# A two-layer graph attention kernel: the first loads reordered and made contiguous, the first products started on half a block, the h3 products placed between the first scores, and the norm of W summed over partitions by TensorE

**Trace summary.** One profiled execution on the slowest core, in us unless ns is written; L12 is line 12 of the kernel. 1 busy time (PEld: TensorE's weight loads), 2 busy tenths in 40 slices (PEclk: granted clock), 3 DMA queues, 4 the chain that ended last, 5 costly groups with the idle time before them and its releaser, 6 DMA issues.

```text
span 394.9 us, 14299 instructions; the slowest of 8 cores (390.8 to 394.9 us)
## 1 busy us (share of the span) xinstructions
PE 371.4 (94%) x6229; PEld 308.3 (78%) x6229; DVE 330.3 (84%) x774; ACT 298.0 (75%) x375; POOL 36.6 (9%) x50
## 2 busy tenths in 40 slices
PE   7797889999999999999999989899999999999991
PEld 7664656876677667766776678899999999999991
DVE  1479498688786996887989977799989999999985
ACT  2427667686678576877897896799999999998143
POOL 0030000001010010010100112000000000000022
PEclk9999999999999999999999999999999999999996
DMA  7947569789588795895897455035003300200014
GB/s 181 292 105 256 158 148 296 226 217 265 153 246 210 183 222 162 182 295 162 227 220 194 83 108 115 32 111 165 3 5 110 59 3 6 57 5 3 5 66 152
DMA packets 51241, 56.18 MB, mean 142 GB/s; under 512 B 35485, under 2 KB 40810, under 8 KB 50794
## 3 DMA queue, kind: packets, MB, share of 16 engines
q1 hardware_dynamic: 50746, 53.66, 50.8%
q0 software_dynamic: 432, 1.60, 2.1%
HBM read 43.12 MB, written 2.14 MB: 115 GB/s over the span
## 4 chain that ended last, share of the span: by engine, by line
PE 42%; DVE 29%; ACT 14%; issue 10%; DMA 3%; POOL 1%; SPq 0%; POOLq 0%; DVEq 0%; ACTq 0%
PE e_ps L392 16%; ACT masks L1271 10%; DVE masks L1374 6%; DVE masks L1372 6%; PE out_ps L447 6%; PE out_ps L439 6%; PE out_ps L440 5%; DMA q<-w2T 3%; PE x_ps L468 3%; PE pT_ps L425 3%; PE y_ps L375 2%; DVE values L1429 2%; DVE sums L1460 1%; DVE x_all L1490 1%; DVE x_all L1483 1%
## 5 line engine op out<-in xcount | busy, mean ns | idle before, releaser
L1175 PE MATMUL acc<-v,masks 128*128 128x65 f16 x4096 | 129.6, 193 | 2.3 <-issue 2.1
L1175 PEld LDWEIGHTS acc<-v,masks 128*128 128x128 fp8e4 x4096 | 128.6, 97 | 2.8 <-issue 2.6
L1271 ACT ACTIVATE masks<-probs,d_huge 128x2048 fp8e4<-128x2048 f32 (+1 forms) x61 | 104.2, 1793 | 0.0
L439 PE MATMUL out_ps<-h_hi,pT_hi 128*128 128x257 f16 x256 | 59.8, 274 | 0.9 <-ACT gat L601 0.9
L440 PE MATMUL out_ps<-h_lo,pT_hi 128*128 128x256 f16 x256 | 59.6, 273 | 0.0
L392 PE MATMUL e_ps<-xT_hi,y_hi 128*128 128x512 f16 x128 | 48.5, 379 | 2.4 <-DVE y_lo L715 1.5
L392 PE MATMUL e_ps<-xT_hi,y_lo 128*128 128x512 f16 x128 | 48.5, 379 | 0.0
L392 PE MATMUL e_ps<-xT_lo,y_hi 128*128 128x512 f16 x128 | 48.5, 379 | 0.0
L1372 DVE SCALAR_TENSOR_TENSOR masks<-masks,adjT 128x512 int32<-128x512 int32 (+1 forms) x80 | 46.2, 577 | 1.3 <-ACT masks L1271 1.2
L1374 DVE TENSOR_TENSOR masks<-masks,adjT 128x512 int32<-128x512 int32 (+1 forms) x80 | 46.1, 577 | 0.0
L593 ACT ACTIVATE pT_hi<-pT_ps 128x512 f16<-128x512 f16 x64 | 37.9, 593 | 9.2 <-PE pT_ps L425 9.1
(11 more groups left out here) (151 smaller groups left out, 538.5 us busy)
## 6 DMA issues: line engine op xcount, KB each, us to landing
adj_in<-adj SPq DMA_DIRECT2D x32, 512.0 KB, 5.1
adjT_in<-adj_turned SPq DMA_DIRECT2D x32, 512.0 KB, 5.2
probs<-s_rows SPq DMA_DIRECT2D x3, 1024.0 KB, 5.8
probs<-xT SPq DMA_DIRECT2D x4, 512.0 KB, 11.7
x_all<-x SPq DMA_DIRECT2D x4, 512.0 KB, 7.1
out<-x_all SPq DMA_DIRECT2D x16, 128.0 KB, 2.0
v<-values POOLq DMA_DIRECT2D x3, 520.0 KB, 5.4
q<-w SPq DMA_DIRECT2D x2, 256.0 KB, 7.8
```

What stands on the lines that cost most here:

```text
L439: nc.tensor.matmul(out_ps[:, 0:C + 1], w_hi, h3_hi[:, j, :], start=(j == 0), stop=False)
L1175: ins = nc.tensor.matmul(into, weights, v[:, h % 2, l, j, m], start=(first and unit == m == l == 0), stop=True, skip_group_check=True)
L1271: nc.scalar.activation(masks[:, slot(NT * h + j), 0, cols], s_row, ACT.Relu, bias=d_huge[:, h, j:j + 1], scale=HUGE, saturate=False).then_ ...
```

**Starting point.**

- median of 3 runs: 399.99 us (396.1 to 447.74)
- profiled execution, span of the slowest core: 394.9 us
- profiled execution, spans of the eight cores: 390.8 to 394.9 us
- TensorE matmuls busy: 371.4 us, 94%
- VectorE busy: 330.3 us, 84%
- ScalarE busy: 298.0 us, 75%
- GpSimd busy: 36.6 us, 9%
- mean granted clock, this core: 0.992

**Task.**

```python
# layer 0
h1, h2, h3 = x @ W1, x @ W2, x @ W3
e = leaky_relu(h1 @ h2.T, 0.2)
e = where(adj > 0, e, -1e12)
x = layernorm(x + relu(softmax(e) @ h3))
# layer 1, H = 4 heads of D = 64
q = (x @ W).reshape(N, H, D)
e = leaky_relu(q @ a[:D] + (q @ a[D:]).T)          # per head
e = where(adj > 0, e, -9e15)
x = layernorm(x + elu(softmax(e) @ q))
```

**Change tried.** The host lays out every input by partition, and W1 and W2 come as one tensor. The weights of A are loaded first, then the first block of xT, then W3; W and a are loaded after the edges of tile 1. TensorE runs 50 warm-up matmuls instead of 110, makes A and the first y before any h3, and puts the h3 units 0 to 3 between the four score banks of tile 0. The first block of xT is split in two halves, of which the first y needs only the first. ScalarE instead of VectorE writes the high part of W3. The logit columns come from a product over all heads and a reduction instead of one instruction for each head, and they and the squares of W stand behind the splits of tile 1. The sum of squares over partitions is a matmul with ones, followed by a copy and the same power as before, one tile later.

```diff
@@ -123,11 +122,14 @@
         q_rows = q.rearrange("p t h e -> p t (h e)")
-        w1T_in, w2T_in = q_rows[:, 0:KC, 0:C], q_rows[:, KC:2 * KC, 0:C]
-        w3_in, w_in = q_rows[:, 2 * KC:3 * KC, 0:C], q_rows[:, 3 * KC:4 * KC, 0:C]
-        a_rows = q_rows[:, 4 * KC, 0:2 * D].rearrange("p (s d) -> p s d", s=2)
-        products = q_rows[:, 4 * KC + 1:7 * KC + 1, 0:C].rearrange("p (c s) d -> p c s d", c=KC)
-        w_ext = q.rearrange("p t h e -> p (t h e)")[:, 0:KC * (C + 2 * H)].rearrange("p (k e) -> p k e", k=KC)
+        flat = q.rearrange("p t h e -> p (t h e)")
+        w12_in = flat[:, 0:2 * KC * C].rearrange("p (w k c) -> p w k c", w=2, k=KC)
+        w1T_in, w2T_in = w12_in[:, 0], w12_in[:, 1]
+        w3_in = flat[:, 2 * KC * C:3 * KC * C].rearrange("p (k c) -> p k c", k=KC)
+        w_in = flat[:, 3 * KC * C:4 * KC * C].rearrange("p (k c) -> p k c", k=KC)
+        a_rows = flat[:, 4 * KC * C:4 * KC * C + 2 * D].rearrange("p (s d) -> p s d", s=2)
+        products = flat[:, 5 * KC * C:7 * KC * C].rearrange("p (s k c) -> p s k c", s=2, k=KC)
+        w_ext = flat[:, 0:KC * (C + 2 * H)].rearrange("p (k e) -> p k e", k=KC)
         xT_in = probs[:].rearrange("p s n -> p (s n)").rearrange("p (b c n) -> p b c n", b=NB, c=KC)
@@ -226,17 +231,17 @@
-            for b in range(NB):
-                sp.dma_start(xT_in[:, b], xT[:, b * BANK:(b + 1) * BANK].rearrange("(k p) n -> p k n", p=P)
-                             ).then_inc(xT_loaded[b], 16)
-                if b == 0:
-                    sp.dma_start(w3_in, W3.rearrange("(k p) d -> p k d", p=P)).then_inc(w3_loaded, 16)
-                    for dst, src in ((w1T_in, w1T), (w2T_in, w2T)):
-                        sp.dma_start(dst, src.rearrange("(k p) c -> p k c", p=P)).then_inc(w12_loaded, 16)
+            def load_xT(b):
+                sp.dma_start(xT_in[:, b], xT[b]).then_inc(xT_loaded[b], 16)
+            sp.dma_start(w12_in, w12).then_inc(w12_loaded, 16)
+            load_xT(0)
+            sp.dma_start(w3_in, W3).then_inc(w3_loaded, 16)
+            for b in range(1, NB):
+                load_xT(b)
             for half in range(2):
                 load_edges(0, half)
-            sp.dma_start(w_in, W.rearrange("(k p) d -> p k d", p=P)).then_inc(w_loaded, 16)
-            sp.dma_start(a_rows.rearrange("p s d -> p (s d)"), a.partition_broadcast(P)).then_inc(w_loaded, 16)
             def load_turned_edges(n):
                 j, half = divmod(n, 2)
                 if n > 1:
@@ -269,13 +274,14 @@
             def load_x(quarter):
                 tiles = slice(quarter * NT // 4, (quarter + 1) * NT // 4)
-                sp.dma_start(x_all[:, tiles], x[tiles.start * P:tiles.stop * P].rearrange("(t p) c -> p t c", p=P)
-                             ).then_inc(x_loaded[quarter], 16)
+                sp.dma_start(x_all[:, tiles], x[:, tiles]).then_inc(x_loaded[quarter], 16)
             load_turned_edges(0)
...
                 load_edges(1, half)
+            sp.dma_start(w_in, W).then_inc(w_loaded, 16)
+            sp.dma_start(a_rows.rearrange("p s d -> p (s d)"), a.partition_broadcast(P)).then_inc(w_loaded, 16)
             load_x(0)
@@ -323,9 +329,6 @@
-            pool.wait_ge(norm_full, 1)
-            nc.gpsimd.partition_all_reduce(square_sum[:, 1:2], square_sum[:, 0:1], P,
-                                           bass.bass_isa.ReduceOp.add).then_inc(square_sum_full, 1)
             pool.wait_ge(square_sum_full, 1)
@@ -364,8 +367,11 @@
                     pe.wait_ge(a_lo_full, 1)
+                    pe.wait_ge(xT_first_lo, 1)
                 else:
                     pe.wait_ge(y_lo_full, block_)
+                if block_ == 2:
+                    pe.wait_ge(square_sum_full, 1)
                 if block_ > S_PART_AT[0] // YT + 1:
@@ -398,6 +404,7 @@
                     pe.wait_ge(w3_hi_full, 1)
+                    pe.wait_ge(w3_lo_full, 1)
                 pe.wait_ge(xT_lo_full[2 * unit * P // BANK], 1)
@@ -406,8 +413,6 @@
                     for xt, w in ((xT_hi, w3_hi), (xT_lo, w3_hi), (xT_hi, w3_lo)):
-                        if unit == m == 0 and w is w3_lo:
-                            pe.wait_ge(w3_lo_full, 1)
                         for k in range(KC):
@@ -470,6 +475,13 @@
+            def spread_norm():
+                pe.wait_ge(norm_full, 1)
+                pe.wait_ge(ones_made, 1)
+                pe.wait_ge(y_lo_full, 2)
+                nc.tensor.matmul(y_ps[:, 0:1], st.ones[:], square_sum[:, 0:1], start=True, stop=True).then_inc(norm_spread, 1)
             def turn_s_part(part):
@@ -486,26 +498,23 @@
             pe.wait_ge(ident16_ready, 1)
-            keep_warm(110)
+            keep_warm(50)
+            make_a()
+            make_y(0)
             make_h3(0)
-            make_a()
+            make_e(0, 0)
             make_h3(1)
-            make_y(0)
+            make_e(0, 1)
             make_h3(2)
+            make_e(0, 2)
             make_h3(3)
-            make_e(0, 0)
-            make_e(0, 1)
-            make_e(0, 2)
-            make_h3(4)
             make_e(0, 3)
-            make_h3(5)
-            make_h3(6)
+            for unit in range(4, H3_UNITS):
+                make_h3(unit)
             for t in range(NT):
...
                     make_e(t + 1, 0)
-                    if t == 0:
-                        make_h3(7)
                     make_e(t + 1, 1)
                 if t == S_PART_AT[0]:
                     turn_s_part(0)
@@ -517,6 +526,8 @@
                     make_e(t + 1, 3)
                 if t == S_PART_AT[1]:
                     turn_s_part(1)
+                if t == 1:
+                    spread_norm()
                 make_pv_high(t, 0)
                 turn_p(t, 2)
                 if more and t > 0:
@@ -530,11 +541,11 @@
                 make_pv_high(t, 2)
                 if not more:
                     turn_x1(t - 1)
-                elif t > 0:
+                elif t > 1:
                     make_q(t - 1)
                 make_pv_high(t, 3)
                 make_pv_low(t, 0)
-                if not more:
+                if t == 1 or not more:
                     make_q(t - 1)
                 make_pv_low(t, 1)
             keep_warm(58)
@@ -547,6 +558,13 @@
                 act.wait_ge(xT_loaded[b], 16)
                 nc.scalar.activation(xT_hi[:, b], xT_in[:, b], ACT.Copy).then_inc(xT_hi_full[b], 1)
+            def high_xT_half(half):
+                cols = slice(half * BANK // 2, (half + 1) * BANK // 2)
+                act.wait_ge(xT_loaded[0], 16)
+                nc.scalar.activation(xT_hi[:, 0, :, cols], xT_in[:, 0, :, cols], ACT.Copy
+                                     ).then_inc((xT_first_hi, xT_hi_full[0])[half], 1)
             def high_y(block_):
@@ -632,24 +650,28 @@
-            high_xT(0)
-            high_h3(0)
+            high_xT_half(0)
             act.wait_ge(a_made, 1)
             nc.scalar.activation(a_hi[:].rearrange("p k c -> p (k c)"), y_ps[:], ACT.Copy).then_inc(a_hi_full, 1)
+            high_xT_half(1)
+            act.wait_ge(w3_loaded, 16)
+            nc.scalar.activation(w3_hi, w3_in, ACT.Copy).then_inc(w3_hi_full, 1)
+            high_y(0)
+            high_xT(1)
+            high_h3(0)
+            high_xT(2)
             high_h3(1)
-            high_xT(1)
-            high_y(0)
-            high_xT(2)
+            high_xT(3)
             high_h3(2)
-            high_xT(3)
-            for unit in range(3, 6):
-                high_h3(unit)
+            high_h3(3)
             leaky(0, 0)
+            high_h3(4)
             leaky(0, 1)
             leaky_maximum(0)
-            high_h3(6)
+            high_h3(5)
             exponentials(0, 0)
             exponentials(0, 1)
+            high_h3(6)
             high_h3(7)
             for t in range(NT - 1):
                 if t > 0:
@@ -674,10 +696,10 @@
                 exponentials(t + 1, 1)
                 if makes_y(t) is not None:
                     high_y(makes_y(t))
+                if t == 1:
+                    extended_w()
                 if t > 0:
                     copy_q(t - 1)
-                if t == 0:
-                    extended_w()
                 if t < NT - 2:
                     linked(2 * t + 1)
                 if t in NEAR_STEPS:
@@ -710,6 +732,13 @@
                 nc.vector.tensor_tensor(xT_lo[:, b], xT_in[:, b], xT_hi[:, b], ALU.subtract
                                         ).then_inc(xT_lo_full[b], 1)
+            def low_xT_half(half):
+                cols = slice(half * BANK // 2, (half + 1) * BANK // 2)
+                dve.wait_ge((xT_first_hi, xT_hi_full[0])[half], 1)
+                nc.vector.tensor_tensor(xT_lo[:, 0, :, cols], xT_in[:, 0, :, cols], xT_hi[:, 0, :, cols], ALU.subtract
+                                        ).then_inc((xT_first_lo, xT_lo_full[0])[half], 1)
             def low_y(block_):
                 dve.wait_ge(y_hi_full, block_ + 1)
```

(141 more changed lines are left out.)

**Forecast.** The prediction took the loads and the norm to bound the kernel ahead of a full TensorE. Gains of 6 and 2 us less 2.5 gave 5.5 us; from 400 us it forecast 393 us, range 388 to 397.

**Effect.** Change in run time: +1.5%.

The changed kernel takes 404.04 us (median of 4 runs, 403.05 to 405.34), the kernel before in the same series 398.05 us: a ratio of 1.0153, 95% interval 1.0109 to 1.0197. It is slower by about 6 us, where the prediction's sum was 5.5 us less, its likeliest time 393 us and its range 388 to 397. The change is within the 2% that the prediction gave 0.67, but on the other side.

A forecast was written before the change was run, and what follows sets the result against it.

The forecast's parts named there:

- TensorE as the limit behind 60 us: From 60.5 to 82 us TensorE is busy for all 21.50 us, so an earlier arrival moves the end by as much.
- The earlier loads and the new order of the first products: Head of the kernel: weights first in the queue and 60 warm-ups fewer bring tile 1's last score about 6 us earlier.
- The end of VectorE's wait for GpSimd's power of the norm: Before tile 1's exponentials: without VectorE's 2.93 us idle until 44.74, they could start 2 us sooner.
- What the new norm part would give back at tile 1: Tile 1, before rows are normalised and turned: two powers in series, squares and logit columns behind the splits, 2.5 us lost.
- The strongest way to the other side: The 8.40 us before GpSimd's power belong to it and are paid at tile 1 before normalising: 402 us; no separate chance.

**Why the prediction was wrong.**

The prediction was 393 us, with a range of 388 to 397; the changed kernel took 404.04. The main cause of the slowdown is where the changed kernel finishes W for the first q. W's scaling and high part follow both exponentials of tile 2 on ScalarE, and its low part follows all four splits of tile 2 on VectorE, so it ends at about 62 us and TensorE waits 3.64 us for it; then TensorE runs at half clock. With W's high and low parts put ahead of the exponentials and splits, and nothing else changed, the ratio to the kernel before fell from 1.0153 to 1.0001, some 6 us. With the whole norm part put back it was 0.995.

- The prediction took TensorE as the limit behind 60 us, so that a shift of the head moves the end. This was right in kind: in both kernels tile 3 to tile 15 takes 152 us on the median core. It also means that a microsecond lost at tile 1 is not recovered, and this is what happened.
- The earlier loads and the new order of the first products were to bring the last score of tile 1 six microseconds earlier. On the slowest cores that bank starts at 33.66 instead of 39.27 us, 5.6 earlier; the product of the weights ends near 8 us, inside the 6 to 8 estimated. On the median core the bank starts at 33.7 instead of 37.7 us, 3.9 earlier. The step holds for the core that was read and is a third too large for the chip. With the old front and the new norm part the kernel took 1.0259 of the time before, so the front is worth about 1% beside the changed norm part.
- The end of VectorE's wait for GpSimd's power of the norm was to free 2 us. On the slowest core the exponentials of tile 1 start 7.5 us earlier (38.28 for 45.83), of which 5.6 are the head, so this held there too. But three of eight cores had that wait before (2.1, 2.1 and 2.9 us); on the other five the power had ended in time. The term was read from one core.
- What the new norm part would give back at tile 1 was put at 2.5 us, with the two powers in series and W's work behind the splits named as its parts. This is the step that failed: nearly 10 us were given back. On the core shown, the lead of 7.5 us at the exponentials is 4.3 us at the first mask of tile 2 (48.64 for 52.94), since VectorE's two products, two reductions and the squares, about 3 us, now stand ahead of it. It is 3.3 us at the turned rows (54.21 for 57.51), and a lag of 2.4 us at the reciprocals of tiles 2 and 3 (82.23 for 79.84 and 93.96 for 91.54). On the median core a lead of 3.9 us at the last score of tile 1 became a lag of 6.0 us at the reciprocal of tile 3, so that core gave back as much. The powers together cost the 1.21 us that VectorE waits. What was left out is the wait of the first q for W's low part, which the diff shows: the order of VectorE's program puts the low part behind the splits of tile 2, and the splits behind the exponentials. In the kernel before the low part was done 3.4 us before the first q began.
- The description of the change and the prediction put the logit columns and the squares behind the splits of tile 1. In the program the first product and its reduction stand ahead of these splits, at 41.67 us against 42.91 for the first split, so part of the work delays the probabilities themselves.
- The clock was not in the sum at all. On the core shown TensorE was idle for 2.25 and 3.64 us, and each time the granted clock fell to 0.50, that is 1.2 GHz; a 128x512 matmul took 0.61 instead of 0.38 us. With extra matmuls in the two gaps the clock stayed at 1.00 on that core and the ratio fell from 1.0153 to 1.0106, about 2 us with overlapping intervals; the median core took 1.4 us less. The Trainium skill, page TensorE: Matmul & The Clock Gate, section Part 1: The HAM clock gate, says that the array's clock is halved for lack of activity and set back by it; this trace agrees, with 0.50 behind both gaps. Behind the first gap the clock fell on four of the eight cores and stayed at 1.00 on another that had waited 2.85 us, so the length of a gap alone did not decide it.
- The strongest way to the other side was that the 8.4 us between GpSimd's sum over partitions and its power belong to the power, which would make 402 us. This did not happen: behind the norm's copy the power starts within 0.07 us and takes 0.56 us. The time came near 402 us through other waits.
- The forecast also left its own sum: 400 less 5.5 is 394.5 us, and the step from there to 393 was given no term. The kernel before took 398.05 us in the end.

About 6 of the 8 us that separate the changed kernel from the one with the norm part put back are the place of W's parts. The remaining difference, 1.0001 against 0.995, lies within overlapping intervals; at the median core it is 1.7 us. The work on W between the splits, and the norm's matmul, copy and powers ahead of the normalising, are left for it. With W's work moved to tile 0 as well the ratio was 0.9977, and the median core gained about 0.7 us; how the rest divides is open.

**What to carry to other kernels.**

When small work is moved off a busy start, follow it in the program order of every engine to its first reader, and compare the time when it will end with the time when the reader is due. Where the engine that reads it is full behind that point, as TensorE was here, no later stage gives the wait back. Moving work between places on the same engine gains little while that engine stands in the chain at both: about 3 us of VectorE's work cost nearly the same at tile 0 as at tile 1, with a gain of about 0.7 us at the median core. A wait read on the slowest core should be looked up on the others before it enters a sum.

**What the runs showed of the hardware.**

Gaps of TensorE cost clock in the middle of a kernel that is 93% busy: behind 2.25 us without a matmul the granted clock was 0.50 for the next 3.0 us on one core, while another core of the same execution kept 1.00 behind 2.85 us. Around the wait of 3.2 to 3.7 us for the first q the clock was 0.50 for a time on all eight cores. Filling two gaps with 66 small matmuls won 1.4 to 1.9 us although the data that the first q needs came no earlier. GpSimd's sum over partitions and the power behind it took different times on different cores of one run: from VectorE's sum of the squares to the end of the power it was 8.6 us on one core (end at 36.97) and 14.2 on another (end at 44.74). The matmul with ones and the copy that replaced the sum took about 0.4 and 0.16 us.
